# A decoder layer on 8 cores: query stacks by row selection on TensorE, key stacks SBUF to SBUF, top-k masks added to turned scores by matmuls, and a new call order

## The chip, the cores and the metric

The kernel runs on all 8 cores of one Trainium2 chip. Each core does two of the 16 sequences, with no talk between cores. The metric is the device time of the slowest core, in microseconds (us). Cores 0 to 3 are one die, 4 to 7 the other. PE is TensorE's matmul stream, PEld its weight loads, DVE VectorE, ACT ScalarE, POOL GpSimd, SP the queue of SyncE.

## What is computed

```python
# x: (16, 100, 256), ctx_1024: (16, 361, 256), all float32
def attn(x, ...):                     # 8 heads of 32, top 10 of 100 keys
    Q, K, V = heads(Wq, bq), heads(Wk, bk), heads(Wv, bv)
    scores = einsum('bhqd,bhkd->bhqk', Q, K) * 32 ** -0.5
    thr = top_k(scores, 10)[0][..., 9:10]
    probs = softmax(where(scores >= thr, scores, -inf))
    attn = einsum('bhqk,bhkd->bhqd', probs, V) -> (B, S, D)
    distilled = (attn.reshape(-1, 64) @ Wd.T + bd).reshape(B, S, D)
    gate = sigmoid(x.mean(1) @ Wg.T + bg) @ Wgp.T + bgp
    return (gate * distilled + (1 - gate) * attn) @ Wo.T + bo
def xattn(query, context, ...):       # 16 heads of 16, 361 keys
    scores = einsum('bhid,bhjd->bhij', q, k) * 16 ** -0.5
    return softmax(scores) @ v -> @ Wout + bout
def ffn(x, ...):
    x_prev = x shifted by one token
    xr, xk = mu_r * x + (1 - mu_r) * x_prev, mu_k * x + (1 - mu_k) * x_prev
    return sigmoid(xr @ W_r.T) * (square(relu(xk @ W_k.T)) @ W_v.T)
x = layernorm(x + attn(x, ...)); x = layernorm(x + xattn(x, ctx_1024, ...)); x = layernorm(x + ffn(x, ...))
```

## The kernel before

Each engine has its own list of calls, written out by hand; an engine does them strictly in that order and waits on semaphores. `b` is the sequence (0 or 1).

**Self-attention.** `project_qk` makes queries and keys of both sequences (L619), `scores1` the scores (L630); ACT copies them to SBUF (`evac_s1`). DVE finds the tenth largest of each row by `top8` (L1037), `without_top8` (L1046), `next8` (L1052). ACT makes the exponentials head by head (`exps1`, 16 calls on 100x100, L419), and DVE sets what is under the threshold to zero (`keep`, L1060, `p1`). PE turns the result (`turn_p1`, L701), ACT copies it out (`evac_pT`, L424), and `values1` (L713) multiplies it with the values. `turn_a1`, `distil`, `mix1`, `out1` (L738), `residual1`, a layer norm (`stats`, `mean_var`, on POOL `inv_std` with two operations, on DVE `norm`) and `turn_norm` lead to `project_q2` (L754).

**Cross-attention.** Scores are made twice. First `scores_max` (L774, 32 rows deep, 362 columns) for each of 16 heads, of which DVE takes the maximum per query (`head_max`, L1090), through three banks of PSUM in turn. Four maxima at a time are turned into a row (`max_row`, L789) and written into row 96 of the query stack (`evac_mrow`, L464). Then `scores2` (L808) makes the scores in turned form with three terms stacked in the rows of one product: `qstack` holds rows 0 to 31 and 32 to 63 the queries' high part, 64 to 95 the low part; `kstack` holds the keys' high part, low part and high part. High is the value rounded to fp32r, low what is left (`low_keys` L316 and `low_queries` L322 on POOL). ACT takes the exponential (`exp2`, L475, two banks in turn), and `values2` (L824) multiplies with the values. Both stacks are made by way of DRAM: SP writes high and low part out (`spill`, L234), waits, and reads them back in the order of the stack (`stack`, L237). All of it is on one SP queue, in the order keys 0, spill of keys 1, queries 0, keys 1, queries 1.

**End.** `turn_out`, `turn_a2`, `out2` (L849), a layer norm, the feed-forward part (`mix_k` L857, `mix_r` L866, `mix_out` L875), the last norm and the store.

PE's list mixes projections of keys and values (`project_k2` L670, `project_v2` L685) between these steps.

Of the kernel before, what the change touches and what calls it, by code (L numbers as in the profile page):

```python
# [4 lines left out]
F32 = mybir.dt.float32  # L13
F32R = mybir.dt.float32r
# [8 lines left out]
P = 128  # L23
# [7 lines left out]
PAIR = 2 * DH2  # L31
NP2 = H2 // 2
PC = P // PAIR
VW2 = 32
H4 = 4
NG = H2 // H4
UNITS = NG * 3
# [4 lines left out]
KEYS = 121  # L42
NK = 3
SCP = NK * KEYS
SCR = SC + 1
WARM = 6
LAST = SC - (NK - 1) * KEYS
# [12 lines left out]
def decoder_layer(nc, x, xT, ctxT, wpack, vecs, rows, wd, wg, wgp, eye, out):  # L60
    es = ExitStack()
    with es:
# [48 lines left out]

# [20 lines left out]

# [14 lines left out]
        k_dram, q_dram = ([[nc.dram_tensor(f"{n}_dram{b}_{i}", [C, P, width], F32, kind="Internal").ap()  # L147
                            for i in range(2)] for b in range(NB)] for n, width in (("k", SC), ("q", 2 * S)))
# [14 lines left out]

# [1117 lines left out]
```

## Time and profile before

| | us |
|---|---|
| median of 3 runs (98.19 to 98.64) | 98.52 |
| the profiled execution | 98.6 |
| its span, slowest core (core 7) | 96.8 |
| spans of all cores | 91.2 to 96.8 |
| PE, PEld busy in the span | 81.0, 58.7 |
| DVE, ACT, POOL busy | 49.8, 43.9, 24.3 |

The span is from the first to the last instruction of a core, the 1.8 us to the execution's own time lie around it. Groups of instructions are named by line, engine and tiles. A float32 product is recorded as two matmuls, an fp32r product as one. "Granted clock" is TensorE's clock as a share of 2.4 GHz: 1.00 is 2.4 GHz and 0.50 is 1.2 GHz. A time called q below is the end of `project_q2(0)`, 40.2 us in core 7.

### The profile page before, as it was taken

How to read it: one execution, taken by the hardware profiler on the slowest of the kernel's cores; microseconds unless marked ns; L12 is line 12 of the kernel's file. 1: busy time of each engine (PE TensorE's matmuls, PEld its weight loads, DVE VectorE, ACT ScalarE, POOL GpSimd, SP SyncE). 2: the span in 40 equal slices, each digit the busy share in tenths (PEclk: the TensorE clock that was granted, in tenths of full speed). 3: DMA queues.
4: the chain of work that ended last, by engine and by line, in shares of the span. 5: the costliest groups of instructions: out<-in, count | busy, mean ns of one | idle time of the engine just before them, and what ended most of it. 6: DMA issues, size and time to landing. Idle time of an engine off the chain costs nothing.

```text
span 96.8 us, 1658 instructions; the slowest of 8 cores (91.2 to 96.8 us)
## 1 busy us (share of the span) xinstructions
PE 81.0 (84%) x558; PEld 58.7 (61%) x558; DVE 49.8 (51%) x177; ACT 43.9 (45%) x115; POOL 24.3 (25%) x47
## 2 busy tenths in 40 slices
PE   5879799966999998999956999999999994888600
PEld 1359577735989865855525567676696872656200
DVE  5601199999740443487880544334251416538750
ACT  0042459769046056485673653424558762131100
POOL 7999300710007015753040000000000030030330
PEclk9999999998555558999995555555556999999996
DMA  2999999500501998596599953800000000000011
GB/s 64 183 262 271 255 295 316 217 12 0 153 0 44 145 242 177 176 165 141 131 158 197 252 150 53 202 7 0 0 0 0 0 7 0 0 0 3 0 38 47
DMA packets 7983, 10.55 MB, mean 109 GB/s; under 512 B 728, under 2 KB 6624, under 8 KB 7848
## 3 DMA queue, kind: packets, MB, share of 16 engines
q1 hardware_dynamic: 7976, 10.46, 44.8%
q8 instruction: 4, 0.07, 0.3%
q14 instruction: 3, 0.02, 0.1%
HBM read 7.96 MB, written 2.50 MB: 108 GB/s over the span
## 4 chain that ended last, share of the span: by engine, by line
PE 65%; DVE 13%; issue 6%; DMA 5%; ACT 5%; POOL 1%; SPq 1%; POOLq 1%; DVEq 0%
PE ps L808 12%; PE ps L774 9%; PE ps L824 8%; PE ps L713 5%; DMA w<-in_wpack 5%; PE ps L619 4%; PE ps L685 3%; PE ps L738 3%; DVE top L1037 3%; PE ps L789 3%; PE ps L670 2%; PE ps L849 2%; PE ps L754 2%; DVE rest L1046 2%; PE ps L837 2%
## 5 line engine op out<-in xcount | busy, mean ns | idle before, releaser
L1090 DVE TENSOR_REDUCE m<-ps 100x1 fp32r<-100x361 f32 x32 | 15.1, 526 | 14.0 <-PE ps L774 14.0
L475 ACT ACTIVATE pe<-ps 121x400 f32<-121x400 f32 x24 | 11.1, 504 | 12.6 <-PE ps L808 12.6
L808 PE MATMUL ps<-qstack,kstack 128*121 128x256 f32 x48 | 13.1, 417 | 1.9 <-issue 1.9
L327 POOL TENSOR_SCALAR var<-mv 100x1 f32<-100x1 f32 x6 | 1.4, 228 | 44.5 <-DVE mv L1027 44.5
L808 PEld LDWEIGHTS ps<-qstack,kstack 128*121 128x121 f32 x48 | 9.9, 281 | 4.4 <-issue 3.2
L774 PE MATMUL ps<-kh,qh 32*100 32x362 f32 x32 | 9.5, 498 | 0.3 <-DVE m L1090 0.2
L824 PE MATMUL ps<-pe,vx 121*32 121x100 f32 x192 | 8.1, 321 | 0.0
L670 PE MATMUL ps<-ctx,w 128*128 128x361 f32 x16 | 6.8, 546 | 0.0
L824 PEld LDWEIGHTS ps<-pe,vx 121*32 121x32 f32 x192 | 5.6, 140 | 1.8 <-issue 0.9
L713 PE MATMUL ps<-v,e 100*100 100x34 f32 x32 | 5.8, 347 | 0.9 <-ACT e L424 0.9
L774 PEld LDWEIGHTS ps<-kh,qh 32*100 32x100 f32 x32 | 3.9, 200 | 4.1 <-issue 1.9
L619 PE MATMUL ps<-xT_sb,w 128*128 128x200 f32 x16 | 5.4, 510 | 1.0 <-DMA w<-in_wpack 1.0
L713 PEld LDWEIGHTS ps<-v,e 100*100 100x100 f32 x32 | 5.5, 275 | 1.1 <-ACT e L424 1.1
L685 PE MATMUL ps<-w,ctx 128*121 128x256 f32 (+1 forms) x24 | 6.2, 388 | 0.0
L619 PEld LDWEIGHTS ps<-xT_sb,w 128*128 128x128 f32 x16 | 4.6, 306 | 2.5 <-DMA xT_sb<-in_xT 1.3
L419 ACT ACTIVATE e<-s,negm 100x100 f32<-100x100 f32 x16 | 4.9, 368 | 1.4 <-DVE negm L1042 1.4
L1060 DVE SCALAR_TENSOR_TENSOR rest<-s,top,e 100x100 f32<-100x100 f32 x16 | 5.4, 399 | 0.0
L279 POOL MEMSET kstack<- 32x2888 f32 x2 | 5.0, 2504 | 0.3 <-POOLq L1273 0.3
L685 PEld LDWEIGHTS ps<-w,ctx 128*121 128x121 f32 (+1 forms) x24 | 4.2, 183 | 1.4 <-issue 0.4
L1031 DVE TENSOR_SCALAR xn<-y,mv,rstd 100x256 f32<-100x256 f32 x6 | 2.4, 408 | 4.1 <-POOL rstd L329 4.1
L464 ACT ACTIVATE qstack<-ps 1x400 fp32r<-1x400 f32 x8 | 3.9, 492 | 1.2 <-PE ps L789 1.1
L670 PEld LDWEIGHTS ps<-ctx,w 128*128 128x128 f32 x16 | 3.5, 226 | 1.3 <-issue 0.5
(106 smaller groups left out, 134.1 us busy)
## 6 DMA issues: line engine op xcount, KB each, us to landing
kstack<-k_dram SPq DMA_DIRECT2D x6, 361.0 KB, 6.8
w<-in_wpack SPq DMA_DIRECT2D x6, 256.0 KB, 5.4
w<-in_wpack SPq DMA_DIRECT2D x1, 1280.0 KB, 11.6
qstack<-q_dram SPq DMA_DIRECT2D x6, 200.0 KB, 3.9
ctx<-in_ctxT SPq DMA_DIRECT2D x2, 361.0 KB, 6.8
k_dram<-kh SPq DMA_DIRECT2D x2, 361.0 KB, 4.6
k_dram<-kl SPq DMA_DIRECT2D x2, 361.0 KB, 5.3
q_dram<-qh SPq DMA_DIRECT2D x2, 200.0 KB, 6.2
```

The lines of the kernel that those rows point to most:

```text
L279: pool.memset(kstack[b][TOP:P, :, 0:SC].bitcast(F32), 1.0).then_inc(stack_ok, 1)
L419: act.activation(e1[b][:, h], s1[b][:, h], ACT.Exp, bias=negm1[b][:, h:h + 1], scale=SCALE1).then_inc(e1_ok[b], 1)
L475: act.activation(pe2[:, (UNITS * b + u) % SLOTS], scores[:, :, 0:2 * S], ACT.Exp, scale=SCALE2).then_inc(exp_ok[b], 1)
L619: last = pe.matmul(ps[:, QK1[n][c], 0:NB * S], W[n][:, i, c * P:(c + 1) * P], xT_sb[:, i].rearrange("p b s -> p (b s)"), start=(i == 0), s ...
L670: mm = pe.matmul(ps[:, K2[u], 0:SC], W["k2"][:, i, u * P:(u + 1) * P], ctx[:, b, i], start=(i == 0), stop=(i == C - 1))
L685: mm = pe.matmul(ps[0:n, V2[b][kc // 2], (kc % 2) * D:(kc % 2 + 1) * D], ctx[:, b, i, kc * KEYS:kc * KEYS + n], W["v2"][:, i], start=(i == ...
L713: last = pe.matmul(ps[0:S, MISC1[b], h * VW1:(h + 1) * VW1], pT1[b][:, g], v1[:, b, h], start=True, stop=True)
L774: pe.matmul(ps[0:S, MAX[(H2 * b + h) % len(MAX)], 0:SCR], qh[b][r, c, t], kh[b][r, c], start=True, stop=True).then_inc(max_ps[b], 1)
L808: last = pe.matmul(ps[0:KEYS, EXPS[u % 2], i * QW:(i + 1) * QW], kstack[b][:, 2 * g + i, kc * KEYS:(kc + 1) * KEYS], qstack[b][:, 2 * g + ...
L824: last = pe.matmul(ps[VW2 * j:VW2 * (j + 1), OUT2, g * S:(g + 1) * S], vx[b][:, kc, H4 * g + j], pe2[:, (UNITS * b + u) % SLOTS, j // 2, ( ...
L1060: dve.scalar_tensor_tensor(p1[b][:, h], s1[b][:, h], top2[b][:, h, TOPK - 9:TOPK - 8], e1[b][:, h], ALU.is_ge, ALU.mult).then_inc(p1_ok[b], 1)
L1090: dve.tensor_reduce(m2[b][:, h:h + 1], ps[0:S, MAX[(H2 * b + h) % len(MAX)], 0:SC], AX.X, ALU.max).then_inc(max_ok[b], 1)
```

## The change

1. **Queries.** `mask_q2` on DVE makes both masked copies of the queries, `high_q2` on ACT rounds them; `select` on PE multiplies them by matrices of zeros and ones (`selh`, `sell`, made on POOL from the identity), which puts rows 32j to 32j+31 into the three places of the stack; `evac_stack` on ACT copies 96 rows into `qstack`. It takes 8 `select` of two products each. The DRAM copies are gone.
2. **Keys.** 24 DMAs from `kh` and `kl` straight to `kstack`, instead of 4 writes to DRAM and 6 reads. The low parts of sequence 0 are computed later on POOL.
3. **Mask of the top ten.** `dropped` on DVE makes, for each head, 1 where a score is under the threshold, plus the row's maximum divided by 2 to the 60. PE makes the turned scores anew (`scores_turned`) and adds that tile times -2**60 (`drop_keys`); ACT's `exp1` reads four heads at once. `exps1`, `keep`, `turn_p1`, `evac_pT` are gone.
4. **Loads.** The first halves of the columns of Wq and Wk, `vec` and `ident` are issued by ACT; the other halves by SP.
5. **Smaller ones.** `add_eps` is a DVE call; `square` is on ACT; the products with zeros `keep_early` and `keep_maxed` (twice) are called; `turn_out(1)` is ahead of `turn_norm(0, 1)`.
6. **Order.** All five lists of calls are new.

The diff, cut to its core:

```diff
             sp.dma_start(xT_sb[:], xT).then_inc(xT_in, 16)
-            sp.dma_start(w[:, 0:1], wpack[:, 0:1]).then_inc(q1_in, 16)
-            sp.dma_start(w[:, 1:2], wpack[:, 1:2]).then_inc(k1_in, 16)
-            sp.dma_start(vec[:], vecs).then_inc(vec_in, 16)
+            sp.dma_start(w[:, 0:2, :, P:D], wpack[:, 0:2, :, P:D]).then_inc(qk2_in, 16)
...
+            def stack(b, place, part):
+                for j in range(PC):
+                    sp.dma_start(kstack[b][COPY[place]:COPY[place] + PAIR].rearrange("r (c j) k -> r c j k", j=PC)[:, :, j, 0:SC].bitcast(F32),
+                                 part[PAIR * j:PAIR * (j + 1), :, 0:SC].bitcast(F32)).then_inc(kstack_in[b], 16)
...
+            stack_high_keys(0, 0)
+            stack_high_keys(0, 2)
+            stack_low_keys(0)
+            stack_high_keys(1, 0)
...
             def inv_std(b, k):
-                pool.wait_ge(ln[k][b], 3)
-                pool.tensor_scalar(var[k][b][:], mv[k][b][:, 1:2], EPS, None, ALU.add).then_inc(ln[k][b], 1)
                 pool.wait_ge(ln[k][b], 4)
...
+            def exp1(b, c):
+                act.wait_ge(pT_ps, 2 * b + c + 1)
+                act.activation(pT1[b][:, HC1 * c:HC1 * (c + 1)], ps[0:S, TURN:TURN + HC1, 0:S], ACT.Exp, scale=SCALE1
+                               ).then_inc(pT_ok, 1)
...
+            act.dma_start(vec[:], vecs).then_inc(vec_in, 16)
+            act.dma_start(w[:, 0:2, :, 0:P], wpack[:, 0:2, :, 0:P]).then_inc(qk_in, 16)
+            act.dma_start(ident[:], eye).then_inc(ident_in, 16)
...
+            def scores_turned(b, c):
...
+                for j in range(HC1):
+                    r = slice(DH1 * j, DH1 * (j + 1))
+                    pe.matmul(ps[0:S, TURN + j, 0:S], k1[r, c, b], q1[r, c, b], start=True, stop=False)
+
+            def drop_keys(b, c):
+                for j in range(HC1):
+                    pe.wait_ge(drop_ok[b], HC1 * c + j + 1)
...
+                    last = pe.matmul(ps[0:S, TURN + j, 0:S], drop[b][:, HC1 * c + j], nbig[:], start=False, stop=True)
+                last.then_inc(pT_ps, 1)
...
+            def select(b, j):
+                pe.wait_ge(ql_ok[b], C)
+                pe.wait_ge(qh_ok[b], C)
...
+                for parts, rows in ((qh, selh), (ql, sell)):
+                    last = pe.matmul(ps[0:TOP, SEL[b][j], 0:C * 2 * S], rows[:, j],
+                                     parts[b][:].rearrange("p c t q -> p (c t q)"), start=(rows is selh),
+                                     stop=(rows is sell))
+                last.then_inc(sel_ps[b], 1)
...
+                for h in range(HC1 * c, HC1 * (c + 1)):
+                    dve.tensor_scalar(drop[b][:, h], s1[b][:, h], top2[b][:, h, TOPK - 9:TOPK - 8],
+                                      lift[b][:, h:h + 1], ALU.is_lt, ALU.add).then_inc(drop_ok[b], 1)
```

PE between the first mask and `out1` of sequence 0, before:

```order
L701 MATMUL ps<-ident,rest0 100x100 [waits s1_ok,ident_in,p1_ok0]
L701 MATMUL ps<-ident,rest0 100x100 x3
L713 MATMUL ps<-v1,e10 100x34 [waits s1_ok,v2_ok0,v1_ok,pT_ok0]
L713 MATMUL ps<-v1,e10 100x34 x3
L657 MATMUL ps<-g_sig,wgp_sb 128x2 [waits sig_ok]
```

and now (L692 is `drop_keys`, L685 `scores_turned`, L673 `project_v2`, L702 `values1`):

```order
L685 MATMUL ps<-q1,k1 100x100 x3
L692 MATMUL ps<-nbig,drop0 100x100 [waits nbig_ok,drop_ok0]
L692 MATMUL ps<-nbig,drop0 100x100 [waits drop_ok0] x3
L673 MATMUL ps<-w,ctx 121x256 [waits gate_ok,v2_in,ctx_in0]
L673 MATMUL ps<-w,ctx 121x256
```

All of `project_v2(0)` has moved from before the wait for the mask to behind it.

PE around the last maxima of sequence 0 and the first `scores2`, before:

```order
L789 MATMUL ps<-identr,m20 1x100 x3
L774 MATMUL ps<-kh0,qh0 100x362 [waits max_ok0] x4
L789 MATMUL ps<-identr,m20 1x100 [waits mrow_ok0,max_ok0]
L789 MATMUL ps<-identr,m20 1x100 x3
L808 MATMUL ps<-qstack0,kstack0 121x256 [waits kstack_in0,v2_ok1,qstack_in0,mrow_ok0]
L808 MATMUL ps<-qstack0,kstack0 121x256
```

and now (L778 is `scores_max`, L792 `max_row`, L812 `scores2`, L595 `keep_early`, L758 `select`):

```order
L778 MATMUL ps<-kh0,qh0 100x362 [waits max_ok0] x2
L812 MATMUL ps<-qstack0,kstack0 121x256 [waits kstack_in0,pT_ok,qstack_ok0,mrow_ok0]
L812 MATMUL ps<-qstack0,kstack0 121x256
L595 MATMUL ps<-warm 128x512 [waits qm_ok0]
L812 MATMUL ps<-qstack0,kstack0 121x256 [waits v2_ok1]
L812 MATMUL ps<-qstack0,kstack0 121x256
L792 MATMUL ps<-identr,m20 1x100 [waits mrow_ok0,max_ok0]
L792 MATMUL ps<-identr,m20 1x100 x3
L778 MATMUL ps<-kh0,qh0 100x362 [waits max_ok0] x3
```

The first `scores2` stands ahead of three maxima of its own sequence, and `select` of sequence 1 comes right behind them.

POOL behind the first layer norm, before and now:

```order
L333 TENSOR_TENSOR xres0<-xn0_0,row_sb 100x256 [waits ln0_0]
L316 TENSOR_TENSOR kl1<-kt21,kh1 128x361 [waits kh_ok1,k2_ok1] x2
L327 TENSOR_SCALAR var0_1<-mv0_1 100x1 [waits ln0_1]
L329 TENSOR_TENSOR rstd0_1<-var0_1,mhalf 100x1 [waits ln0_1]
L322 TENSOR_TENSOR ql0<-qm0,qh0 128x200 [waits qm_ok0,qh_ok0] x2
```

and now:

```order
L314 TENSOR_TENSOR ql0<-qm0,qh0 128x200 [waits qm_ok0,qh_ok0] x2
L323 TENSOR_TENSOR xres0<-xn0_0,row_sb 100x256 [waits ln0_0]
L303 TENSOR_TENSOR xbo1<-x_sb,row_sb 100x256 [waits x_in]
L308 TENSOR_TENSOR kl1<-kt21,kh1 128x361 [waits kh_ok1,k2_ok1]
L308 TENSOR_TENSOR kl0<-kt20,kh0 128x361 [waits kh_ok0,k2_ok0] x2
```

The low queries have moved ahead, the low keys of sequence 0 behind them.

## Rows read from the trace of the kernel before

**Rows 1.** Spans and mean granted clock of two cores.

```profile
core 4: 91.2 us, clock 0.860
core 7: 96.8 us, clock 0.796
```

**Rows 2.** Core 7, stretches: busy PE, PEld, DVE, ACT, POOL; granted clock; DMA share, GB/s.

```profile
20.00:23.20 3.20, 1.56 (x12) 0.91 (x11) 3.20 (x23) 3.09 (x11) 0.00 (x0) 1.00 0.00 0
23.20:36.90 13.70, 13.70 (x62) 11.82 (x62) 6.48 (x27) 5.36 (x17) 2.60 (x6) 0.50 0.52 108
36.90:47.10 10.20, 9.70 (x57) 6.80 (x55) 6.51 (x17) 6.24 (x17) 5.14 (x8) 1.00 0.68 150
47.10:50.50 3.40, 2.40 (x15) 0.99 (x12) 3.18 (x7) 3.09 (x9) 0.79 (x2) 1.00 0.99 195
50.50:74.40 23.90, 22.70 (x190) 16.45 (x194) 8.38 (x18) 11.68 (x25) 0.42 (x1) 0.50 0.39 88
74.40:79.40 5.00, 5.00 (x105) 4.08 (x99) 1.45 (x4) 3.33 (x10) 0.79 (x2) 1.00 0.01 3
```

**Rows 3.** Core 4 by stretches, same columns.

```profile
48.60:62.20 13.60, 12.35 (x103) 8.76 (x103) 5.31 (x11) 6.12 (x13) 0.41 (x1) 0.50 0.73 160
62.20:73.80 11.60, 11.46 (x192) 8.54 (x184) 4.52 (x11) 8.63 (x20) 0.79 (x2) 1.00 0.01 1
```

**Rows 4.** Core 4's timeline: start, us, what, [idle before it].

```profile
49.85 1.18 PE L808 MATMUL ps<-qstack,kstack 128*121 128x256 f32 x4 [1.97 <-issue]
...
73.93 0.50 ACT L480 ACTIVATE oT<-ps 128x400 f32<-128x400 f32 x1 [0.53 <-PE ps L824]
```

**Rows 5.** Core 7's chain of work that ended last: start, us, what.

```profile
6.64 3.74 PE ps L619 x12
...
12.06 1.42 DVE top L1037 x8
...
13.68 1.86 DVE rest L1046 x8
...
32.71 1.81 PE ps L738 x4
...
39.34 0.87 PE ps L754 x8
...
49.79 1.91 issue
51.70 1.18 PE ps L808 x4
...
62.81 1.49 PE ps L824 x32
64.30 1.14 PE ps L808 x4
...
74.84 0.66 PE ps L808 x4
...
78.16 1.21 PE ps L824 x48
79.40 0.51 ACT oT L480
```

**Rows 6.** Groups: line, engine, tiles, xcount | busy us, mean ns | idle before.

```profile
L1090 DVE TENSOR_REDUCE m<-ps 100x1 fp32r<-100x361 f32 x32 | 15.1, 526 | 14.0 <-PE ps L774 14.0
L475 ACT ACTIVATE pe<-ps 121x400 f32<-121x400 f32 x24 | 11.1, 504 | 12.6 <-PE ps L808 12.6
L327 POOL TENSOR_SCALAR var<-mv 100x1 f32<-100x1 f32 x6 | 1.4, 228 | 44.5 <-DVE mv L1027 44.5
...
L774 PE MATMUL ps<-kh,qh 32*100 32x362 f32 x32 | 9.5, 498 | 0.3 <-DVE m L1090 0.2
...
L1060 DVE SCALAR_TENSOR_TENSOR rest<-s,top,e 100x100 f32<-100x100 f32 x16 | 5.4, 399 | 0.0
...
L316 POOL TENSOR_TENSOR kl<-kt,kh 128x361 fp32r<-128x361 f32 x4 | 3.5, 887 | 0.5 <-ACT kh L397 0.5
```

More of the change, by code:

```diff
@@ L646, in gate_hidden, with project_v1 @@
+            def project_v1(b):
+                pe.wait_ge(v1_in, 16)
+                pe.wait_ge(s1_ok, NB * C)
+                for i in range(C):
+                    mm = pe.matmul(ps[0:S, V1, b * D:(b + 1) * D], xT_sb[:, i, b], W["v1"][:, i], start=(i == 0),
+                                   stop=(i == C - 1))
+                mm.then_inc(v1_ps, 1)
             def gate_hidden():
@@ L714, in values1 @@
+            def values1(b, c):
+                pe.wait_ge(pT_ok, 2 * b + c + 1)
+                if c == 0:
+                    pe.wait_ge(v1_ok, 1)
+                    pe.wait_ge(v2_ok[0], 2)
+                for j in range(HC1):
+                    h = HC1 * c + j
+                    last = pe.matmul(ps[0:S, MISC1[b], h * VW1:(h + 1) * VW1], pT1[b][:, h], v1[:, b, h],
                                      start=True, stop=True)
-                if k == 1:
+                if c == C - 1:
@@ L884, in _ @@
             scores1(1, 1)
-            gate_hidden()
-            project_v1(0, 0)
             project_k2(0, 0, 0)
             project_k2(0, 0, 1)
-            project_v2(0, 0, 0)
-            project_v2(0, 0, 1)
-            project_v2(0, 1, 0)
-            project_v2(0, 1, 1)
+            project_v1(0)
+            gate_hidden()
+            project_v1(1)
+            gate_out()
+            scores_turned(0, 0)
+            drop_keys(0, 0)
+            project_v2(0, 0)
+            project_v2(0, 1)
+            project_v2(0, 2)
+            scores_turned(0, 1)
+            drop_keys(0, 1)
+            values1(0, 0)
+            values1(0, 1)
+            project_k2(1, 0, 0)
             project_k2(0, 1, 0)
-            project_v1(0, 1)
+            turn_a1(0)
+            scores_turned(1, 0)
+            drop_keys(1, 0)
+            distil(0)
             project_k2(0, 1, 1)
-            project_v2(0, 2, 0)
-            project_v2(0, 2, 1)
-            project_v1(1, 0)
-            project_k2(1, 0, 0)
+            out1(0)
+            scores_turned(1, 1)
+            values1(1, 0)
             project_k2(1, 0, 1)
-            turn_p1(0, 0)
-            turn_p1(0, 1)
-            values1(0, 0)
-            gate_out()
-            values1(0, 1)
-            turn_p1(1, 0)
-            project_v1(1, 1)
-            turn_a1(0)
-            turn_p1(1, 1)
-            values1(1, 0)
-            distil(0)
+            drop_keys(1, 1)
+            turn_norm(0, 0, MISC1[0], 256, aT1_ps)
             values1(1, 1)
-            out1(0)
+            project_q2(0)
             turn_a1(1)
@@ L975, in _ @@
             max_row(1, 1)
-            for n in range(8, 12):
-                values2(0, n)
             scores2(1, 0)
             scores2(1, 1)
-            for n in range(13, 16):
-                scores_max(1, n)
+            scores_max(1, 13)
+            scores_max(1, 14)
             max_row(1, 2)
+            scores_max(1, 15)
             scores2(1, 2)
@@ L1191, in _ @@
             mean_var(1, 0)
-            round_ident()
+            add_eps(1, 0)
+            for n in range(0, 5):
+                head_max(0, n)
             norm(1, 0)
-            for n in range(0, 16):
+            for n in range(5, 11):
+                head_max(0, n)
+            mask_q2(1)
+            for n in range(11, 16):
                 head_max(0, n)
```

738 lines of the change are left out of this document (369 added, 369 removed).

## The prediction

> **What bounds the kernel now.** I first read the list of cores [rows 1]: core 7 takes 96.8 us and core 4 takes 91.2 us on the same program, and the granted clock is what differs. The stretches of core 7 [rows 2] then show two long periods at 1.2 GHz, 23.2 to 36.9 and 50.5 to 74.4, with PE recorded busy for 13.70 of 13.70 us and 22.70 of 23.90 us. In between and at the end it is at 2.4 GHz. What PE did before each fall is alike: from 20.0 to 23.2 it had 12 matmuls and was idle half the time, since DVE worked on the top ten (3.20 of 3.20 us); from 47.1 to 50.5 it had 15 small ones, since DVE read maxima (3.18 us). So the stage from the first `scores2` to the last `values2`, 51.7 to 79.4, is PE at half clock. ACT waits 12.6 us for `scores2` in it and DVE 14.0 us for `scores_max` [rows 6], so neither is the bound. The prices tell the same: four matmuls of `scores2` take 1.14 us in the low stretch and 0.66 in the high one, `values2` 1.49 for 32 and 1.21 for 48 [rows 5].
>
> What a us at half clock costs is seen from the two cores. Core 4 has the stage from 49.85 to 73.93, that is 24.1 us [rows 4], with 12.35 us of it at 1.2 GHz [rows 3]. Core 7 has 27.7 us, with 22.7. The difference is 3.6 us for 10.35, or **0.35 us for each us at the low clock**. With no low clock the stage would then last 24.1 - 12.35 x 0.35 = 19.8 us.
>
> **The sum, part by part.** All times are of core 7; q is the end of `project_q2(0)`, 40.2 us.
>
> *Start.* `project_qk` is 12 records in 3.74 us from 6.64 [rows 5], and DVE starts its first maxima at 12.06. `scores1(0, 0)` no longer waits for the last half of the keys (about 0.5 us), and the first load asks for half the columns of both matrices. Whether these land sooner, nothing shows. The lower bound is nothing, the upper 1.3 us (both effects and a shorter wait for data); I take 0.8. The Trainium skill, page "DMA: Bandwidth & Descriptors", section "Issuing engines are not separate DMA queues", says that issue from several engines saves only issue time as all run on the same 16 engines; by it the load part of this would be nothing and the term 0.5. No row of before shows loads from two queues.
>
> *Top ten, DVE.* From the first maxima to the end of `dropped(0, 1)` DVE has 24 MAX at 0.175 (1.42 / 8), 12 replacements at 0.232 (1.86 / 8) [rows 5], 12 masks, and four small ones. A mask of 100x100 with two scalars is not in the trace. L1060, of that size and with one more tile to read, is busy 5.4 / 16 = 0.34 us each [rows 6], a MAX has 0.175. I take 0.22, nearer to the MAX, since it too reads one tile; the upper end adds 1.4 us to q. 4.2 + 2.8 + 2.6 + 0.7 = 10.3, from 11.3 to 21.6. Before, the masks of sequence 0 ended at about 21.5, so DVE gains nothing. Two things change behind it: ACT does one exponential for four heads, where it had four and then a copy, and the four lay beside DVE's work; and both `values1(0)` follow each other. But `project_v2(0)`, 12 matmuls, now stands behind the wait for the first mask (18.4 us by the same sum), so PE idles some 1 us ahead of it. I walk the list on to `out1(0)`: values 21.8 to 24.5, a pair of `project_k2`, `turn_a1`, `scores_turned` and `drop_keys(1, 0)`, `distil`, one `project_k2`, `out1`. At 2.4 GHz it ends at 29.1, at 1.2 GHz at 32.4 (before 34.5: the four records of `out1` took 1.81 us at the low clock [rows 5]). From there to q PE has `scores_turned(1, 1)`, both `values1(1)`, half a `project_k2`, the mask, `turn_norm` and `project_q2` (0.87 at the high clock [rows 5]), beside a norm that takes as long as before: 5.3 us high, 7.3 low. So q is between 34.4 and 39.7. Before, the low clock held for 13.7 us here. Now pieces of `project_k2`, which are dense 128-row products, fill PE's gaps, and I take half the stretch: **q = 37.0, 3.2 us sooner**.
>
> *q to the first `scores2`.* Before 11.5 us (40.2 to 51.7), at the end of which stand 1.91 us in which PE waits for the stacks that come back from DRAM [rows 5]. Now: masks 0.9 on DVE, high part 0.35 on ACT, two low parts on POOL at 0.6, so `select` can start at q + 2.4. Three of them, `out1(1)` and a part of `project_v2(1)` end at q + 6. The maxima's three banks first serve `select`, and DVE's `residual1(1)` with its statistics stands ahead of the maxima: DVE starts them at q + 6.7 where it started at q + 1.7. Ten maxima at 0.45 and a norm bring `scores2(0, 0)` to **q + 12.2**. So the removed trip to DRAM is worth nothing by itself; 1.91 us of wait are traded for a later start of the maxima. The keys' last low part is ready on POOL at q + 7.0 (`low_keys` has 0.887 [rows 6] and stands behind queries, residual and bias), and its four DMAs have 5 us to land. A copy from SBUF to SBUF is not in the trace. If these take over 5 us, that is the wait which takes the place of the one removed.
>
> *The stage.* Of the 19.8 us at the high clock, all stays. Added are 8 products of `select(1)`, 3 maxima and a max row, and `keep_early`. A product of 96x400 is not in the trace. By columns plus weights against `scores2` (0.66 / 4 = 0.165 for 256 + 121 [rows 5]) it is 0.22 us, at most 0.35 if it cost as a float32 record of 361 columns; 8 x 0.22 = 1.8. Three maxima at 0.17 to 0.30 (9.5 / 32 [rows 6]), a max row at 0.3 and `keep_early` at 0.3 make 1.2. 19.8 + 3.0 = 22.8 us. ACT had 15.0 us busy in it (11.68 + 3.33 [rows 2]) and now gets four stacks at 0.5 and two max rows, but loses the queries of sequence 1: about 17.5, so it fits under PE with little left; DVE has 21 maxima, 9.5 us. I add 0.5 for ACT's queue: **23.3 us, if the clock stays at 2.4 GHz**.
>
> The Trainium skill, page "TensorE: Matmul & The Clock Gate", section "Back-to-back issue gap", gives N / 2.4 + 2.5 ns for an isolated product. By it `scores2` would be 0.109 us and a product of 400 columns 0.169; the row has 0.165 for the former, so I let the row decide, and the stage would be 0.4 us shorter by the page.
>
> *End.* Before 96.8 - 79.4 = 17.4 us. `turn_out(1)` no longer stands behind two transposes (0.4), and the addition of eps on DVE spares two hops to POOL of 0.25 (L327 itself is 228 ns [rows 6]; I take a DVE call on one column as about as long, so that only the way to POOL and one wait go). 16.5 us.
>
> *Total.* 37.0 + 12.2 + 23.3 + 16.5 = 89.0 us of span against 96.8. With the 1.8 us around it (98.6 - 96.8) it is 90.8; the profiled execution is 0.1 above the median of 98.52. I predict **90.6 us**.
>
> **Why the clock should hold.** In the stage the work is the same per exponential at either clock, so that at 2.4 GHz PE does nearly twice the work per us; core 4 shows that it stays high once it is (11.46 of 11.60 us busy [rows 3]). The fall came in a stretch with 15 thin matmuls in 3.4 us. Now the stretch with maxima holds `project_v2(1)`, a `select`, `project_q2(1)` and soon `scores2`, and nothing waits on DRAM. This is the weakest step, since the metric is the slowest of eight cores.
>
> **Rivals.**
> *A, the clock holds but not everywhere:* on one core it falls for some part of the stage, or the key DMAs land 2 us late and open such a gap. 5 to 13 us at the low clock at 0.35, or the wait itself, give 2 to 5 us: 92.5 to 96, say 94.5. For it: the stretch from q + 8.5 to q + 12 is thin, with five maxima, one transpose pair and one projection. Against: no stretch is as thin as the 15 matmuls of before. Chance 0.22.
> *B, slower:* the clock falls at the first `scores2` as before and stays low for some 22 us on one core, and the first stage is low throughout. Then q = 39.7, the stage 23.3 + 22.7 x 0.35 = 31.2, and `select` costs 0.39 a piece: 39.7 + 12.2 + 31.2 + 16.5 + 1.8 = 101.4. The point from which it decides: (98.5 - 90.6) / 0.35 = 22.6 us at the low clock with q at 37.0, and 15 us with q at 39.7. Chance 0.14.
> *C, the change does not do what it says:* the stack is there no sooner, q is 39.7 as no clock is won (2.7 us back), and the stage is low for 14 us on one core (4.9 us): 98.2. Chance 0.07.
> *D, better:* the first stage is high too, q = 34.6: 88 or less, with the load gain 86.5. Chance of under 87.5: 0.05. The forecast itself, 87.5 to 92.5, has 0.52.
>
> **The numbers.** Faster by over 0.5% (about what a measurement of this kernel can tell from none): forecast, A and D, 0.79. Within: C, 0.07. Slower: B, 0.14. The range leaves out B and half of D: 86.5 to 98.5.
>
> **What would show it.** In the profile after: granted clock 1.00 from q to the end on all cores (step "clock holds"); the stage from the first `scores2` to oT(1) 22 to 25 us; q at 35 to 39; first `scores2` about 12 us behind q, with no wait for `kstack` above 1 us; a `select` record at 0.2 us; DVE's idle time behind `scores_max` well under 14 us. A low clock for over 15 us from `scores2` on, in any core, makes the prediction wrong.

## The result, and the profile after

The changed kernel takes **90.48 us** (median, 89.76 to 91.50) where the kernel before takes 98.52. The ratio is 0.920, with a 95% interval of 0.917 to 0.923. The forecast was 90.6. Ratios, here and below, are taken from undisturbed executions alone, in which neither die lags behind the other; medians are of all.

The list of cores after the change; it answers to [rows 1]:

```profile
core 0: 87.8 us, clock 0.965
core 2: 82.7 us, clock 0.984
core 4: 83.1 us, clock 0.986
core 5: 88.0 us, clock 0.965
core 7: 86.9 us, clock 0.936
```

Before, the eight clocks were 0.80 to 0.86. Now all are 0.93 or more, and still the slowest core needs 5.3 us more than the fastest. Core 5, the slowest, in stretches that follow its own steps (duration, busy time of each engine with its count of instructions, granted clock, DMA share, GB/s); it answers to [rows 2]:

```profile
core 5: us, PE busy (x) PEld busy (x) DVE busy (x) ACT busy (x) POOL busy (x), PEclk, DMA share, GB/s
0.00:7.45 7.45, 2.75 (x7) 0.74 (x7) 3.01 (x10) 1.49 (x2) 6.92 (x8) 1.00 0.59 138
7.45:13.10 5.65, 5.65 (x20) 5.17 (x20) 0.42 (x1) 0.86 (x2) 4.90 (x18) 1.00 1.01 307
16.92:20.34 3.42, 3.42 (x9) 1.61 (x7) 3.42 (x24) 0.00 (x0) 0.00 (x0) 0.50 0.53 202
20.34:37.85 17.51, 17.22 (x135) 13.11 (x135) 11.74 (x56) 7.24 (x19) 4.16 (x9) 1.00 0.17 38
37.85:49.81 11.96, 11.72 (x66) 7.74 (x65) 8.39 (x22) 7.21 (x19) 5.73 (x8) 1.00 0.27 64
49.81:71.14 21.33, 21.22 (x305) 15.75 (x303) 12.62 (x30) 17.23 (x41) 3.19 (x5) 1.00 0.18 41
71.14:88.00 16.86, 9.33 (x48) 5.96 (x48) 8.89 (x29) 3.94 (x11) 1.64 (x3) 0.92 0.05 14
```

The two long stretches at 1.2 GHz are gone; 3.42 us are left, from 16.92 to 20.34. From there to the last `values2` (71.14) PE is busy in 50.16 of 50.80 us, at 2.4 GHz. (The 0.92 of the last row is a fall behind PE's last product.) The stage from the first `scores2` to that point is 21.3 us in each of the eight cores, where it was 24.0 to 27.6, and the clock stands at 1.00 in all of it. Outside the stage it does not in every core. In core 7 a low stretch reaches 2.0 us past q (36.34), in core 1 another 1.3 us, and core 6 falls again behind the stage (core 7, then core 6):

```profile
34.90:38.32 3.42, 3.42 (x14) 2.62 (x13) 1.29 (x4) 1.49 (x6) 1.04 (x2) 0.50 0.27 60
```

```profile
72.07:78.90 6.83, 6.08 (x20) 4.46 (x19) 2.22 (x8) 1.39 (x4) 0.55 (x1) 0.50 0.00 1
```

One entry for core 5 misleads: the clock stands at 1.00 up to 13.10 because the record holds nothing ahead of its first change. The durations tell the level there. Next stands PE's order in time of core 5 and then of core 1 (start, duration, instruction, idle time before it and what ended it):

```profile
7.45 5.70 PE L606 MATMUL ps<-xT_sb,w 128*128 128x200 f32 x16 [3.53 <-DMA w<-in_wpack]
13.08 0.61 PE L620 MATMUL ps<-k,q 32*100 32x100 f32 x8
...
36.74 1.11 PE L743 MATMUL ps<-x1T,w 128*128 128x100 f32 x8
40.04 0.40 PE L758 MATMUL ps<-qh,selh 128*96 128x400 f32 x1
40.28 0.34 PE L758 MATMUL ps<-ql,sell 128*96 128x400 f32 x1
40.46 0.34 PE L758 MATMUL ps<-qh,selh 128*96 128x400 f32 x1
...
49.81 0.49 PE L812 MATMUL ps<-qstack,kstack 128*121 128x256 f32 x2
```

```profile
5.77 2.97 PE L606 MATMUL ps<-xT_sb,w 128*128 128x200 f32 x16 [1.85 <-DMA w<-in_wpack]
```

The same 16 products of `project_qk` take 5.70 us in core 5 and 2.97 in core 1: core 5 begins them 1.7 us later and does them at 1.2 GHz. That, 4.4 us at the first `scores1`, is more than the whole 4.0 us by which core 5 ends later.

From the page, groups of instructions (busy time, mean ns of one, idle time before them and its releaser) and two DMA issues (KB each, us to landing):

```profile
L1117 DVE TENSOR_REDUCE m<-ps 100x1 fp32r<-100x361 f32 x32 | 15.3, 527 | 4.0 <-PE ps L778 3.7
L463 ACT ACTIVATE pe<-ps 121x400 f32<-121x400 f32 x24 | 10.9, 501 | 2.7 <-PE ps L812 2.5
L812 PE MATMUL ps<-qstack,kstack 128*121 128x256 f32 x48 | 9.3, 310 | 0.0
...
kstack<-kh SPq DMA_DIRECT2D x16, 90.2 KB, 2.2
kstack<-kl SPq DMA_DIRECT2D x8, 90.2 KB, 2.2
```

ACT waits 2.5 us for `scores2` where it waited 12.6, and DVE 3.7 for `scores_max` where it waited 14.0 [rows 6]. PE still is what both wait for, at twice the pace.

### The profile page after: what moved, and what is told of

Read it like the earlier page. It is cut to its first block, busy times and chain, and to the rows that moved or that the text cites. A ratio compares the mean times of both kernels' runs of the same rounds, so it can differ in the third digit from the quotient of the medians.

```text
span 88.0 us, 1772 instructions; the slowest of 8 cores (82.7 to 88.0 us)
## 1 busy us (share of the span) xinstructions
PE 73.3 (83%) x609; PEld 51.7 (59%) x609; DVE 51.5 (59%) x187; ACT 39.8 (45%) x96; POOL 26.5 (30%) x50
## 4 chain that ended last, share of the span: by engine, by line
PE 72%; DMA 7%; ACT 6%; DVE 5%; issue 5%; POOLq 1%; POOL 1%; ACTq 0%; DVEq 0%
PE ps L812 9%; DMA w<-in_wpack 7%; PE ps L778 7%; PE ps L606 6%; PE ps L673 6%; PE ps L827 6%; PE ps L656 5%; PE ps L702 4%; PE ps L758 4%; PE ps L628 3%; PE ps L692 3%; PE ps L792 2%; PE ps L851 2%; PE ps L743 2%; PE ps L727 2%
## 5 line engine op out<-in xcount | busy, mean ns | idle before, releaser
L319 POOL TENSOR_TENSOR rstd<-var,mhalf 100x1 f32<-100x1 f32 x6 | 3.4, 572 | 38.7 <-DVE var L1037 38.7
L812 PE MATMUL ps<-qstack,kstack 128*121 128x256 f32 x48 | 9.3, 310 | 0.0
L812 PEld LDWEIGHTS ps<-qstack,kstack 128*121 128x121 f32 x48 | 6.7, 182 | 1.9 <-issue 1.1
L778 PE MATMUL ps<-kh,qh 32*100 32x362 f32 x32 | 6.8, 390 | 0.0
L673 PE MATMUL ps<-w,ctx 128*121 128x256 f32 (+1 forms) x24 | 6.1, 391 | 0.0
L827 PE MATMUL ps<-pe,vx 121*32 121x100 f32 x192 | 5.6, 253 | 0.0
L314 POOL TENSOR_TENSOR ql<-qm,qh 128x200 fp32r<-128x200 f32 x4 | 2.4, 609 | 9.8 <-ACT qh L441 9.8
L673 PEld LDWEIGHTS ps<-w,ctx 128*121 128x121 f32 (+1 forms) x24 | 4.1, 183 | 1.1 <-issue 0.6
L1079 DVE TENSOR_SCALAR drop<-s,top,lift 100x100 fp32r<-100x100 f32 x16 | 4.7, 377 | 0.0
L827 PEld LDWEIGHTS ps<-pe,vx 121*32 121x32 f32 x192 | 4.0, 109 | 1.0 <-issue 0.2
L778 PEld LDWEIGHTS ps<-kh,qh 32*100 32x100 f32 x32 | 2.9, 158 | 2.8 <-issue 1.1
L358 ACT ACTIVATE q<-ps,vec 128x200 f32<-128x200 f32 x2 | 0.9, 428 | 7.1 <-PE ps L606 7.1
## 6 DMA issues: line engine op xcount, KB each, us to landing
kstack<-kh SPq DMA_DIRECT2D x16, 90.2 KB, 2.2
kstack<-kl SPq DMA_DIRECT2D x8, 90.2 KB, 2.2
```

Source lines behind the costliest of these rows:

```text
L673: mm = pe.matmul(ps[0:n, V2[b][kc // 2], (kc % 2) * D:(kc % 2 + 1) * D], ctx[:, b, i, kc * KEYS:kc * KEYS + n], W["v2"][:, i], start=(i == 0),
L778: pe.matmul(ps[0:S, MAX[(H2 * b + h) % len(MAX)], 0:SCR], qh[b][r, c, t], kh[b][r, c], start=True, stop=True).then_inc(max_ps[b], 1)
L812: last = pe.matmul(ps[0:KEYS, EXPS[u % 2], i * QW:(i + 1) * QW], kstack[b][:, 2 * g + i, kc * KEYS:(kc + 1) * KEYS], qstack[b][:, 2 * g + ...
L827: last = pe.matmul(ps[VW2 * j:VW2 * (j + 1), OUT2, g * S:(g + 1) * S], vx[b][:, kc, H4 * g + j], pe2[:, (UNITS * b + u) % SLOTS, j // 2, ( ...
L1079: dve.tensor_scalar(drop[b][:, h], s1[b][:, h], top2[b][:, h, TOPK - 9:TOPK - 8], lift[b][:, h:h + 1], ALU.is_lt, ALU.add).then_inc(drop_o ...
```

## Experiments

Two theories stood against each other. **Theory C**: the change won TensorE's clock, and all else is small. **Its rivals**: the DRAM trips, or the rewritten softmax, were what cost. Kernels called b_ are edits of the kernel before, those called a_ of the changed one. A "zero product" is a matmul of the zeroed tile `warm` on 128 rows and 512 columns into a free bank; it changes no result.

### b_hold: the kernel before, with its clock held

```diff
             project_q2(1)
+            keep_warm()          # x2; then one behind each scores_max(0, 9..15)
...
             max_row(0, 2)
+            for _ in range(8):
+                keep_warm()
             scores2(0, 0)
             scores2(0, 1)
+            keep_warm()          # 7 in all behind the first five scores2 pairs
```

> The kernel before with 26 zero products of 128 rows and 512 columns between its maxima, in its 1.9 us wait ahead of the first scores2 and behind the first scores2 pairs; nothing else is changed. Theory C (the stage was long because the granted clock was 1.2 GHz for 13.7 to 23.9 us of it): the clock stays at 2.4 GHz from q on in most cores, the stage falls from 27.7 us in core 7 to 21 to 22, some 1.5 us is paid for the products; total 93 to 95.5. Rival (the gain of the change came from the DRAM trips and the softmax on other engines, the clock is a side effect): the stage stays at 26 us or more, total 99 to 101.

The edit has 24 zero products (the text above miscounts them), 17 of them ahead of the first `scores2`. Measured: **94.9 us**, ratio 0.966 (0.955 to 0.976). Core 7 in stretches (first `scores1`, low clock, q and maxima, stage):

```profile
23.02:36.67 13.65, 13.57 (x61) 11.90 (x62) 6.54 (x28) 5.54 (x19) 2.32 (x6) 0.50 0.45 114
36.67:53.68 17.01, 16.53 (x88) 9.75 (x86) 10.48 (x24) 9.42 (x26) 6.63 (x11) 1.00 0.69 179
53.68:74.19 20.51, 20.37 (x296) 14.47 (x295) 9.83 (x22) 14.61 (x33) 0.79 (x2) 1.00 0.26 58
```

The stage is 20.5 us in every core, 7 zero products included, against 27.6 in this core before. No DRAM trip and nothing of the softmax was touched. This shows that the clock, and not the work, made the stage long. The first `scores2` is 13.4 us behind q, 1.9 later than before: what the 17 products cost there, net of the wait that eight of them stand in. By itself this edit wins 3.4% where the whole change wins 8.0%.

### b_hold2: the first half held too

```diff
+            keep_scored()        # x2
             turn_p1(0, 0)
             turn_p1(0, 1)
             values1(0, 0)
+            keep_turned()        # x2; 14 in all, from here to turn_a1(1)
```

> The kernel before with the 26 zero products of b_hold, and 15 more between the masks' turning and the end of out1(0) (two ahead of the first turn_p1, the rest behind values1, gate_out, turn_p1, turn_a1 and distil). b_hold still had 10 to 13.7 us at 1.2 GHz between 22 and 37 us in every core. Theory C (the clock also set the length of that stretch): the clock stays at 2.4 GHz there, project_q2(0) ends 2 to 3.5 us earlier than in b_hold, net of some 2 us for the products; total 91.5 to 93.5. Rival (that stretch waits for VectorE's top ten and ScalarE's exponentials, whatever the clock): project_q2(0) ends no earlier, total 95 to 96.5.

The edit adds 16 products, not 15. Measured: **95.65 us** (94.19 to 96.75), so theory C's total is missed, and the median lies in the range of the rival. The slowest core says why. The clock held from 17 us to the end of the stage in five cores, but not in core 5:

```profile
25.39:39.04 13.65, 13.65 (x58) 10.69 (x57) 3.87 (x15) 2.83 (x10) 1.80 (x4) 0.50 0.52 131
```

It reaches q at 43.6, and the metric is the slowest core. The others answer the question: cores 1, 4 and 6, at 2.4 GHz throughout, have 25.0 to 26.1 us from the first `scores1` to q, with 16 zero products in between (core 6: 10.97 and 36.00). In b_hold's core 1 these are 29.1 us apart, with 13.7 at the low clock. The changed kernel has 23.1 in its core 3, with no low clock. So the clock is worth 3.0 to 4.1 us there, with the products in. If all 16 cost 0.22 us (an estimate from above, as some lie in waits) the old first half at 2.4 GHz needs 21.5 to 22.6 us, if they cost nothing 25.0 to 26.1. Against 23.1, the new softmax with its new call order is then worth anything from 3.0 us gained to 1.6 lost: its own share stays open.

### a_qdram: the changed kernel, queries' stacks through DRAM again

```diff
-            select(0, 0)         # all eight, and all evac_stack on ScalarE
+            spill_queries(0)     # on SP, before stack_low_keys(0)
+            stack_high_queries(0)
             stack_low_keys(0)
+            stack_low_queries(0)
```

> The changed kernel without the eight selecting pairs of products: the queries' stacks go through DRAM again, as before the change; keys' stacks, masks by products and call order stay. Theory C (what the change won in cross-attention is TensorE's clock, and the dense 128-row products of the selection help to hold it): the granted clock falls again for some time between 42 and 70 us in several cores, scores2 to oT(1) takes 24 to 28 us instead of 21.4, and the first scores2 waits up to 2 us for qstack; total 94 to 98. Rival 1 (the DRAM trip alone was the price): the clock holds, the first scores2 comes 2 to 3 us later, the stage keeps 20 to 21 us; total 92 to 93.5. Rival 2 (neither matters; the selection only costs its 16 products of 0.18 us): total 88 to 90.

Measured: **98.04 us** (96.26 to 101.44): nearly the whole gain is lost. Core 5 in stretches, then its first `scores2` in order of time:

```profile
38.05:49.90 11.85, 11.06 (x57) 7.19 (x56) 8.05 (x21) 5.33 (x15) 5.69 (x8) 0.93 0.44 115
49.91:66.98 17.07, 16.23 (x133) 11.36 (x137) 8.16 (x18) 8.24 (x18) 2.64 (x4) 0.50 0.55 129
66.98:77.64 10.66, 10.55 (x172) 7.84 (x164) 4.68 (x12) 7.91 (x19) 0.55 (x1) 1.00 0.01 2
```

```profile
51.16 0.75 PE L835 MATMUL ps<-qstack,kstack 128*121 128x256 f32 x2 [0.84 <-DMA qstack<-q_dram]
```

And the same instructions in core 3, which kept its clock:

```profile
46.56 0.46 PE L835 MATMUL ps<-qstack,kstack 128*121 128x256 f32 x2 [0.20 <-ACT qstack L483]
```

Five of eight cores fell to 1.2 GHz for 17.1 us, within 1.3 us of the first `scores2`, and had stages of 26.5 to 27.0 us. Two more fell for 3.4 us inside the stage (22.7 and 23.5 us). In core 3 the first `scores2` came 12.25 us behind q, against 12.0 with `select`. The 0.20 us of wait there end with ScalarE's max row, not with a DMA. Only in cores 1, 5 and 7 is it a DMA from DRAM that ends the wait, of 0.4 to 0.8 us. (The edit's queue order also adds a wait of 1.1 to 1.9 us for the low keys of sequence 1, in cores 1, 3 and 6.)

### a_qhold: the same, with zero products where the selections stood

```diff
             distil(1)
+            keep_early()         # two for each select: 6 here, 2 at select(0, 3), 8 in the stage
             out1(1)
```

> a_qdram again (queries' stacks through DRAM), with two zero products of 128 rows and 512 columns in the place of each of the eight selecting pairs. a_qdram ran at 98.04 us, with 17.1 us at 1.2 GHz inside the cross-attention stage in five of eight cores; in a core that kept its clock the first scores2 waited 0.2 us for its stack. Theory C (of the selection only its density on TensorE counts, the DRAM trip that it replaces is hidden): the clock holds in every core, the first scores2 comes at q + 12 to 13, total 90 to 92, as the changed kernel. Rival (the DRAM trip costs time by itself): clock high but total 93 us or more. Second rival (the clock fell for another reason than what TensorE does): falls as in a_qdram, 96 or more.

Measured: **90.72 us** (ratio 0.914, 0.904 to 0.924), the time of the changed kernel. Core 6, the slowest, from 39.56 and then its stage:

```profile
39.56:50.44 10.88, 10.88 (x63) 6.94 (x61) 7.59 (x20) 4.58 (x12) 5.17 (x8) 1.00 0.58 151
50.44:72.42 21.98, 21.73 (x305) 15.40 (x303) 12.62 (x30) 15.65 (x37) 3.19 (x5) 1.00 0.38 88
```

With a_qdram this is the main reading of the study: sixteen products of zeros, which compute nothing, give 7.3 us back, and with them the DRAM trip is as good as the selection. (The two runs were on different chips, but the kernel before takes 98.76 us on the one and 98.81 on the other.) Here in no core does a DMA from DRAM end the wait of the first `scores2`. The expectation that the clock holds in every core was missed: between 62.5 and 67.2 three of them fell for 3.4 us. What `select` is worth is that it keeps PE dense just ahead of and in the stage. Which of the two places counts was not tested apart.

### a_sel2: each selection computed twice

```diff
-                for parts, rows in ((qh, selh), (ql, sell)):
+                for parts, rows in ((qh, selh), (ql, sell)) * 2:
```

> The changed kernel with each of the eight selecting pairs computed twice (16 products more, the same result). Starts of two such products stand 0.18 us apart in the changed kernel. If TensorE is what bounds it from q to oT(1), as the chain of waits says, 2.9 us are added: total 93 to 93.8. If ScalarE's and VectorE's queues bound parts of it, less: 91 to 92.5.

Measured: **92.56 us**, ratio 0.948 (0.938 to 0.958), 2.8 points above the changed kernel's, which is 2.8 us, with an uncertainty of about 1. The increment is the 2.9 us of the first theory; the median itself lies just under its range and just over the other. The stage of core 2:

```profile
51.21:74.09 22.88, 22.76 (x311) 17.07 (x311) 12.71 (x30) 17.56 (x41) 3.22 (x5) 1.00 0.14 31
```

It grew from 21.34 to 22.88 in all cores, 0.19 us for each of its 8 added products, and the way from q to the first `scores2` by about 1.1 us or more. PE bounds the stage: what is added on it comes out at the end in full.

### a_spload: the start's loads undone

```diff
-            sp.dma_start(w[:, 0:2, :, P:D], wpack[:, 0:2, :, P:D]).then_inc(qk2_in, 16)
+            sp.dma_start(w[:, 0:1], wpack[:, 0:1]).then_inc(qk_in, 16)
+            sp.dma_start(w[:, 1:2], wpack[:, 1:2]).then_inc(qk2_in, 16)
```

> The changed kernel with Wq and Wk loaded whole, one after the other on SP's queue, as before the change (vec and ident stay on ScalarE's queue). Theory L (splitting both matrices into column halves made their data late: project_qk began at 4.96 to 7.45 after the change, its first four products at 4.3 to 5.4 before): project_qk starts at 4.3 to 5.4 and its last twelve products at about 6.8, gap shorter than 1.5 us; total 1 to 2 us shorter, 88.5 to 89.5. Rival (the arrival is luck of the run, and the halves on two queues are as good): no change, 90.2 to 90.9.

Measured: **90.68 us**, ratio 0.913 (0.906 to 0.920), which is not told apart from 0.920. `project_qk` does begin sooner (4.6 to 6.0 in place of 5.0 to 7.5), but the first `scores1` comes at 9.1 to 12.1 (8.7 to 13.1). Core 3, the slowest, begins first of all but one, then waits for the second matrix and runs at 1.2 GHz:

```profile
4.61 1.67 PE L606 MATMUL ps<-xT_sb,w 128*128 128x200 f32 x4 [0.69 <-DMA w<-in_wpack]
7.75 4.37 PE L606 MATMUL ps<-xT_sb,w 128*128 128x200 f32 x12 [1.47 <-DMA w<-in_wpack]
```

So no gain or loss of the way of loading can be seen.

### a_warm14: a longer warm-up

```diff
-WARM = 6
+WARM = 14
```

> The changed kernel with 14 zero products ahead of the first projection instead of 6. In its profile the 16 products of project_qk took 5.70 us in cores 0, 5 and 6, about 4.7 in cores 2, 3, 4 and 7 and 2.97 in core 1, after an idle wait of 1.0 to 3.5 us for the weights. Theory S (the start lost time to the low clock, on top of late data): project_qk takes about 3 us in every core whose zero products reach until its data are in, the slowest core ends 1.5 to 2.7 us earlier, total 87.8 to 89. Rival (the start hangs on the data alone, and the longer warm-up stands in the way of the cores whose data come early): no gain, 90.5 to 91.5.

Measured: **96.99 us** median, from 87.36 to 99.02. The profiled execution was the 87.36 one. Theory S is right on the start and wrong on the total. In the start, `project_qk` takes 2.87 to 2.97 us in all eight cores, as here in core 0, and that execution is 2.4 us faster than the fastest of the changed kernel.

```profile
1.18 6.16 PE L583 MATMUL ps<-warm 128*128 128x512 bf16 x14 [1.18 <-DVE warm L1164]
7.40 2.97 PE L606 MATMUL ps<-xT_sb,w 128*128 128x200 f32 x16
```

But four of the six executions took 96.1 to 99.0, each with four cores at a mean clock near 0.8. No trace was kept of these; the next run's profile caught an execution of that kind.

### a_fill: products in all waits, and what it caught

```diff
+WARM = 14
             scores1(0, 0)
+            keep_projected()     # x2
...
             scores1(1, 1)
+            keep_scored()        # x4; and 4 more in the waits behind the last values2, 6 in all there
```

> The changed kernel with zero products only where TensorE waits anyway: 14 at the start, 2 behind the first scores1, 4 behind the last, and 2 in each of the three waits behind the last values2. a_warm14 (the first of these alone) gave 87.4 us in its profile but 96 to 99 in others of its executions, with a low clock in half of the cores. Theory C: the 3.4 us at 1.2 GHz between 13 and 20 us and those in the tail go, profiled time 86 to 87.5; whether the stage holds its clock is not helped by it, so other executions may again be at 96 or more. Rival (the long start of a_warm14 itself brings the loss, by what it draws): its median is at 96 or more and no execution is below 87.

Measured: **94.7 us** (88.13 to 95.0), outside what either theory expected. Core 4 and then core 6 of the same execution, in stretches:

```profile
6.20:10.50 4.30, 4.05 (x29) 3.22 (x27) 0.85 (x2) 1.26 (x3) 4.24 (x14) 1.00 0.98 294
10.60:33.40 22.80, 22.19 (x153) 15.64 (x152) 17.13 (x94) 8.08 (x20) 6.08 (x15) 0.81 0.43 126
33.50:40.20 6.70, 6.70 (x27) 5.64 (x28) 1.39 (x4) 3.30 (x11) 2.46 (x4) 0.50 0.25 56
51.26:74.98 23.72, 23.66 (x303) 17.71 (x304) 12.56 (x29) 17.30 (x41) 3.21 (x5) 0.81 0.11 24
```

```profile
45.17:66.51 21.34, 21.23 (x305) 15.77 (x304) 12.62 (x30) 17.21 (x41) 3.21 (x5) 1.00 0.16 37
```

From 10.5 us on, cores 2 to 5 have a granted clock of **0.81**, neither 1.00 nor 0.50, and keep it to the end but for stretches at 0.50. Their stage takes 23.7 us, the others' 21.3. That is not the fall that theory C is about: it begins 37 to 41 us ahead of the stage, and PE was busy 4.05 of 4.30 us before it. The statement in the expectation, that a lost stage clock would bring 96 us, named the wrong cause.

### a_fillk, a_warm10 and a_warmhalf: what brings the 0.81

a_fillk is a_fill with six products more on PE's own path:

```diff
+            keep_turning(1)
             scores_turned(0, 1)
+            keep_turning(3)      # x2, ahead of scores_turned(1, 1); 2 behind project_q2(1), 1 ahead of scores2(0, 0)
```

> a_fill with 6 more zero products on TensorE's own path: 1 ahead of scores_turned(0,1), 2 ahead of scores_turned(1,1), 2 behind project_q2(1), 1 ahead of the first scores2 (0.22 us each, 1.3 us in all). Theory C (a_warm14 lost the stage's clock since TensorE did too little just ahead of it): no execution falls, all between 87.5 and 89.5. Rival (the falls of a_warm14 come from somewhere else): executions at 96 or more remain.

Measured: **96.13 us** (93.9 to 97.3), all four executions with cores at about 0.8. Theory C's reading of a_warm14 falls: the loss comes from somewhere else. Core 1 has one stretch of 77 us:

```profile
11.10:88.50 77.40, 73.86 (x593) 52.03 (x589) 46.98 (x173) 37.24 (x91) 15.62 (x28) 0.81 0.23 60
```

a_warm10 has `WARM = 10` and nothing else.

> The changed kernel with 10 zero products at the start. With 14 (a_warm14, a_fill, a_fillk) the cores that kept the full clock ended at 82 to 86 us, but in most executions some pairs of cores ran at a granted clock of 0.81 from about 11 us to the end and took 90 to 95 us. Theory D (the dense start of all eight cores draws that third level, and more so the longer it is): with 10 it is rarer; median 87.5 to 90. Rival (any start denser than that of the change does it): median 94 to 98 again. Rival 2 (it was chance, not the start): no execution above 91.

Measured: **89.91 us** median, of six executions four at 89.4 to 90.2 and two at 95.8 and 97.1 with a pair of cores at 0.78 to 0.81. So it is rarer, and where it fails to come no gain is seen: the ratio is 0.917 (0.907 to 0.927).

a_warmhalf follows the six products with eight on 64 rows:

```diff
+                for _ in range(8):
+                    pe.matmul(ps[:, SCORE[0], :], warm[0:64, 0:P], warm[0:64], start=True, stop=True)
```

> The changed kernel with its 6 zero products and 8 more that use 64 of the 128 rows. The same length of start as a_warm14 with about half of the array in its last 8 products. Theory D (what counts for the level of 0.81 is how much of the array works, not how long TensorE is busy): no or few executions at 0.81, project_qk at about 3 us in most cores, median 87.5 to 89.5. Rival (the length counts): as a_warm14, median 94 to 98. Rival 2 (half the rows don't hold the clock): project_qk at 4.5 to 5.7 us in most cores as in the changed kernel, median 90 to 91.

Measured: **90.41 us** (90.26 to 91.76), none of seven executions at 0.81, so the length of the start alone does not bring it. The median is that of rival 2, though its reason holds only in part. Five cores had `project_qk` at 2.9 to 3.0 us, but core 2 did not, and it set the time:

```profile
3.85 3.59 PE L585 MATMUL ps<-warm 64*128 64x512 bf16 x8
7.37 5.60 PE L608 MATMUL ps<-xT_sb,w 128*128 128x200 f32 x16
```

The starts with 14 full products gave the 0.81 in 11 of 14 executions, those with 10 in 2 of 6, and the changed kernel, a_spload, a_qhold, a_warmhalf, a_fill6 and a_sel2 in none. Kernels with the long start and with the short one were run on the same two chips. The counts point at the long dense start, but the level itself was seen in two traces only, a_fill's and a_fillk's. Elsewhere it is read off a core's mean clock, and in a_qdram, whose cores have long stretches at 0.50, a mean of 0.80 in one core does not tell the two apart. How the start would bring it, no run shows. Whether the zeros themselves do it, or that all cores then come to real work together and at full clock, stays open.

### a_fill6: the fillers of a_fill behind the short start

```diff
             scores1(0, 0)
+            keep_projected()
+            keep_projected()
             scores1(0, 1)
             scores1(1, 0)
             scores1(1, 1)
+            for _ in range(4):
+                keep_scored()
```

It is a_fill, the four in the tail included, with the six products at the start that the changed kernel has.

> The changed kernel with its own 6 zero products at the start and those of a_fill in the later waits (2 behind the first scores1, 4 behind the last, 6 more in the tail). Theory D (the level of 0.81 comes from the long dense start): none at 0.81; the 3.4 us at 1.2 GHz behind the scores1 and in the tail become rarer, worth some 1 us; median 89 to 90.2. Rival (zero products anywhere bring it): executions at 94 or more.

Measured: **87.83 us** (87.10 to 89.02), ratio 0.898 (0.890 to 0.906) against 0.920 (0.917 to 0.923) of the changed kernel, each to the kernel before on its own chip. That is better than the 89 to 90.2 expected. The slowest core of its profile, core 2:

```profile
7.05 5.70 PE L619 MATMUL ps<-xT_sb,w 128*128 128x200 f32 x16 [3.13 <-DMA w<-in_wpack]
...
13.36 0.59 PE L600 MATMUL ps<-warm 128*128 128x512 bf16 x2
...
15.30 0.81 PE L595 MATMUL ps<-warm 128*128 128x512 bf16 x3 [0.34 <-ACT s L363]
```

```profile
13.20:36.04 22.84, 22.08 (x175) 15.90 (x172) 17.30 (x97) 9.09 (x22) 4.19 (x9) 1.00 0.38 105
```

It starts as badly as core 5 did, but the 3.42 us at 1.2 GHz behind `scores1` are gone. From the first `scores1` to q it takes 23.4 us, where core 5 of the changed kernel took 24.8. In all eight cores it is 23.2 to 23.4 us, in the changed kernel 23.1 to 25.3. The 23.1 are its cores with no low clock there, so the products, which lie in waits that are there anyway, cost next to nothing. And no core needs over 16.9 us behind the stage, where core 6 of the changed kernel, with its second fall, needed 18.9.

## Why the prediction was right, and which terms were off

The mechanism was the one forecast: the stage keeps its clock, as b_hold, a_qdram and a_qhold bear out. That the total is only 0.1 us off is luck in part. The sum is one of spans, and there it is 1.0 us off (89.0 against 88.0); the profiled execution, at 89.76 us, is 0.7 faster than the median that the forecast meets. Some of its terms were worse, and they cancel. In the slowest core:

| step | forecast | measured (core 5) |
|---|---|---|
| q | 37.0 | 37.85 |
| q to the first `scores2` | 12.2 | 11.96 |
| the stage | 23.3 | 21.33 |
| end | 16.5 | 16.86 |
| span | 89.0 | 88.0 |

**Start: wrong.** The forecast took 0.8 us off and let 0 to 1.3 stand, with the first maxima at 11.3. They came at 14.30 in core 5 (12.06 in core 7 before). Data arrived 3.53 us after the warm-up instead of in two parts with short gaps, and PE did all 16 products at 1.2 GHz. The step left out that a later arrival also costs clock. Over the eight cores the middle of the first `scores1` stayed at 10.7 to 10.8, so nothing was won there either. The Trainium skill, page "DMA: Bandwidth & Descriptors", section "Issuing engines are not separate DMA queues", let one expect no more than the time of the issue itself from a second issuing engine. a_spload agrees: 90.68 against 90.48 us.

**Top ten and the way to q: too long by 2.1 us.** From the first maximum to q it took 23.55, forecast was 25.7. The choice "half the stretch at the low clock" was the mis-sized term: 3.4 us at 1.2 GHz were left of 13.7, half was 6.9. A mask has 0.24 us from start to start (four from 19.92 to 20.89) where 0.22 was taken.

**q to the first `scores2`: right**, 11.9 to 12.4 in all cores, with no wait for `kstack`. (The 12.4 is core 7, whose clock was low for the first 2.0 us of it.) Its cover is thinner than the text says. The low keys were ready on POOL at 44.19, 6.3 us behind q, but SP needs 0.62 us for each issue:

```profile
44.22 2.48 SPq L222 DMA_DIRECT2D kstack<-kl  x4
```

With 2.2 us to land, the last is in at 48.3 to 48.9 (counted from the start or the end of its issue), so that 0.9 to 1.5 us are left of the "5 us". That the DRAM trip is "worth nothing by itself" is borne out by a_qhold, which keeps the trip and takes 90.72 us.

**The stage: 2.0 us too long.** At 21.3 us it is also below the 22 to 25 us that the text names as its sign. b_hold sizes the base: 20.51 less 7 products, if each costs 0.22, is 19.0 us at 2.4 GHz, not 19.8, and the price of a low us is (27.63 - 19.0) / 22.7 = 0.38, not 0.35. `select` costs 8 x 0.19 = 1.5, not 1.8. What is left, 21.33 - 19.0 - 1.5 = 0.8, covers the maxima, the row and `keep_early` (1.2 taken), and nothing was due for ACT's queue (0.5 taken). The Trainium skill, page "TensorE: Matmul & The Clock Gate", section "Back-to-back issue gap", has a formula for an isolated product from which 0.169 us for 400 columns is an estimate. The trace has 0.18 from start to start (40.28 to 40.46), nearer to it than to the 0.22 that I took from weights and columns.

**The clock: right for the stage, not to the end.** It was at 2.4 GHz through the whole stage in all eight cores, and from q on in six; in cores 1 and 7 a low stretch begun ahead of q ran on for 1.3 and 2.0 us. The sign "1.00 from q to the end on all cores" did not come: every core had 0.8 to 8.6 us at 1.2 GHz behind the stage. The step is also the weakest, as the text says. Rival B's mechanism was real: leave out the selections and five cores fall. What kept it off was the term that the text lists as a cost, the products of `select`, which it names as cover only in passing. The masks by products, the keys' direct copies and the new call order were not undone by any run, so what they add to that cover is not known.

**End:** 16.9 us for 17.4 before, 0.4 more than forecast. Core 6 took 18.9, since its clock fell there.

Rivals A, C and D did not happen: the clock of no core fell between q and the end of the stage, no wait for `kstack` appeared, and the total is above 87.5.

## What to carry to other kernels

Before a transfer or a softmax is rewritten, put zero products into the waits ahead of a stage at half clock. If the stage shortens by a quarter, as here, the clock is what the stage lacks. Here this alone won 3.4%, with no transfer and no softmax touched. Put such products where PE waits anyway (a_fill6: 10 of them, 2.7 us off the median), and look at every execution and every core, since one core at the low clock is the metric, and in the kernels here with a long dense warm-up most executions lost more than it gave. Price a dense pair of products at its rate on PE, then ask what it does for the clock around it: `select` cost 1.5 us in the stage, and without it or zero products in its place the kernel took 98.04 us.

## What the runs showed of the hardware

A granted clock of 0.81 on cores in pairs (2 and 3 of one die with 4 and 5 of the other in a_fill), from about 10.5 us on and nearly to the end, was not expected. The stage took 23.7 us there and 21.3 on the other cores. The Trainium skill, page "TensorE: Matmul & The Clock Gate", section "Seeing it yourself", tells of a current limiter that takes a whole die to 13/16 of the clock and that operands of zeros don't trip. The level agrees. The whole die does not in the two traces, where two of four cores of each die were hit (by their mean clocks, other executions had all four of one die, or all eight cores). And here the level came the more often the more zero products stood ahead of the real ones (none of 6 executions with 6, 2 of 6 with 10, 11 of 14 with 14).

The record of the clock says nothing ahead of its first change: 1.00 stood beside products that took 5.70 us, where another core had 2.97. And an SBUF to SBUF copy of 90.2 KB landed 2.2 us after its issue, while each issue held SP's queue for 0.62 us.
